# Four buffers and a second DMA queue for the weight preparation of an attention and channel-mix layer on 8 cores

## The edit

The stage gets four load buffers and four cast buffers. Loads of even blocks stay on GpSimd's queue, those of odd blocks go to SyncE's; each waits for the work on the block four before. Each load buffer has a semaphore of its own. The stores stay on GpSimd's queue, and a cast still waits for the store of the block two before. The small bias rows are loaded between SyncE's weight loads. Beside that, the preparation for the first query tile, which is one token wide, gets four PSUM tiles where it had two.

```diff
@@ -166,8 +166,8 @@
 
             with ExitStack() as psc:
                 EP = psc.enter_context
-                wld = [EP(nc.sbuf_tensor(f"wld{i}", [128, D], F32)) for i in range(2)]
-                wcs = [EP(nc.sbuf_tensor(f"wcs{i}", [128, D], BF16)) for i in range(2)]
+                wld = [EP(nc.sbuf_tensor(f"wld{i}", [128, D], F32)) for i in range(4)]
+                wcs = [EP(nc.sbuf_tensor(f"wcs{i}", [128, D], BF16)) for i in range(4)]
                 be1 = EP(nc.psum_tensor("be1", [1, 512], F32))
                 be2 = EP(nc.psum_tensor("be2", [1, 512], F32))
 
@@ -179,14 +179,22 @@
                 store_first = 3 * NB
 
                 t_dG, t_pe, t_dv, t_st = {}, {}, {}, {}
+                sem_of = {}
                 cw = [dWs[0].v, dWs[1].v]
+                cx = [dXs[0].v, dXs[1].v]
                 ct = [dTs[0].v, dTs[1].v]
                 cp, cv = pe0, dv0 + 2
                 for wi, wn in enumerate(wplan):
                     for c2 in range(NB):
                         gi = wi * NB + c2
-                        cw[gi % 2] += 16
-                        t_dG[gi] = cw[gi % 2]
+                        if gi % 2 == 0:
+                            cw[(gi // 2) % 2] += 16
+                            t_dG[gi] = cw[(gi // 2) % 2]
+                            sem_of[gi] = dWs[(gi // 2) % 2]
+                        else:
+                            cx[(gi // 2) % 2] += 16
+                            t_dG[gi] = cx[(gi // 2) % 2]
+                            sem_of[gi] = dXs[(gi // 2) % 2]
                         if wn in ("wq", "wk", "wv"):
                             cp += 2
                         t_pe[gi] = cp
@@ -204,43 +212,59 @@
 
                 bias_dS = {}
 
+                def emit_ffn_store(g, gi):
+                    g.wait_ge(dv.sem, t_dv[gi])
+                    wi, c2 = gi // NB, gi % NB
+                    dTs[gi % 2].inc(g.dma_start(wfd[wplan[wi]][c2], wcs[gi % 4][:]), 16)
+                    assert dTs[gi % 2].v == t_st[gi]
+
+                @blk.gpsimd
+                def _(g):
+                    for wi, wn in enumerate(wplan):
+                        for c2 in range(NB):
+                            gi = wi * NB + c2
+                            if gi % 2 == 0:
+                                if gi >= 4:
+                                    g.wait_ge(dv.sem, t_dv[gi - 4])
+                                    g.wait_ge(pe.sem, t_pe[gi - 4])
+                                ins = g.dma_start(
+                                    wld[gi % 4][:], w_in[wn].rearrange(
+                                        "(b p) d -> b p d", p=128)[c2])
+                                sem_of[gi].inc(ins, 16)
+                                assert sem_of[gi].v == t_dG[gi]
+                            if gi - 2 >= store_first:
+                                emit_ffn_store(g, gi - 2)
+                    for gi in (7 * NB - 2, 7 * NB - 1):
+                        emit_ffn_store(g, gi)
+
                 @blk.sync
                 def _(sy):
                     sy.wait_ge(dS.sem, dS.v)
                     dS.inc(sy.dma_start(rowA[:], b_in["bo"][0:1, 0:512]), 16)
                     dS.inc(sy.dma_start(rowB[:], b_in["bo"][0:1, 512:1024]), 16)
                     bias_dS["bo"] = dS.v
-                    prev_done = dv0 + 2
-                    for wn in ("wq", "wk", "wv"):
-                        sy.wait_ge(dv.sem, prev_done)
-                        sy.wait_ge(dS.sem, dS.v)
-                        dS.inc(sy.dma_start(rowA[:], brow_d[wn][0:1, 0:512]), 16)
-                        dS.inc(sy.dma_start(rowB[:], brow_d[wn][0:1, 512:1024]), 16)
-                        bias_dS[wn] = dS.v
-                        prev_done = t_dv[{"wq": 0, "wk": 1, "wv": 2}[wn] * NB + NB - 1]
-
-                def emit_ffn_store(g, gi):
-                    g.wait_ge(dv.sem, t_dv[gi])
-                    wi, c2 = gi // NB, gi % NB
-                    dTs[gi % 2].inc(g.dma_start(wfd[wplan[wi]][c2], wcs[gi % 2][:]), 16)
-                    assert dTs[gi % 2].v == t_st[gi]
-
-                @blk.gpsimd
-                def _(g):
+                    rows_after = {7: ("wq", dv0 + 2), 15: ("wk", t_dv[7]),
+                                  23: ("wv", t_dv[15])}
                     for wi, wn in enumerate(wplan):
                         for c2 in range(NB):
                             gi = wi * NB + c2
-                            if gi >= 2:
-                                g.wait_ge(dv.sem, t_dv[gi - 2])
-                                g.wait_ge(pe.sem, t_pe[gi - 2])
-                            dWs[gi % 2].inc(g.dma_start(
-                                wld[gi % 2][:], w_in[wn].rearrange(
-                                    "(b p) d -> b p d", p=128)[c2]), 16)
-                            assert dWs[gi % 2].v == t_dG[gi]
-                            if gi - 2 >= store_first:
-                                emit_ffn_store(g, gi - 2)
-                    for gi in (7 * NB - 2, 7 * NB - 1):
-                        emit_ffn_store(g, gi)
+                            if gi % 2 == 1:
+                                if gi >= 4:
+                                    sy.wait_ge(dv.sem, t_dv[gi - 4])
+                                    sy.wait_ge(pe.sem, t_pe[gi - 4])
+                                ins = sy.dma_start(
+                                    wld[gi % 4][:], w_in[wn].rearrange(
+                                        "(b p) d -> b p d", p=128)[c2])
+                                sem_of[gi].inc(ins, 16)
+                                assert sem_of[gi].v == t_dG[gi]
+                            if gi in rows_after:
+                                rwn, rgate = rows_after[gi]
+                                sy.wait_ge(dv.sem, rgate)
+                                dS.inc(sy.dma_start(rowA[:],
+                                                    brow_d[rwn][0:1, 0:512]), 16)
+                                dS.inc(sy.dma_start(rowB[:],
+                                                    brow_d[rwn][0:1, 512:1024]), 16)
+                                bias_dS[rwn] = dS.v
 
                 @blk.tensor
                 def _(t):
@@ -250,14 +274,14 @@
                             continue
                         for c2 in range(NB):
                             gi = wi * NB + c2
-                            t.wait_ge(dWs[gi % 2].sem, t_dG[gi])
+                            t.wait_ge(sem_of[gi].sem, t_dG[gi])
                             if c2 == 0 and wi > 0:
                                 t.wait_ge(dv.sem, t_dv[wi * NB - 1])
                             t.matmul(be1[0:1, :], bet_sb[:, c2:c2 + 1],
-                                     wld[gi % 2][:, 0:512],
+                                     wld[gi % 4][:, 0:512],
                                      start=(c2 == 0), stop=(c2 == NB - 1))
                             mm = t.matmul(be2[0:1, :], bet_sb[:, c2:c2 + 1],
-                                          wld[gi % 2][:, 512:1024],
+                                          wld[gi % 4][:, 512:1024],
                                           start=(c2 == 0), stop=(c2 == NB - 1))
                             pe.inc(mm, 2)
 
@@ -269,20 +293,20 @@
                     for wi, wn in enumerate(wplan):
                         for c2 in range(NB):
                             gi = wi * NB + c2
-                            v.wait_ge(dWs[gi % 2].sem, t_dG[gi])
+                            v.wait_ge(sem_of[gi].sem, t_dG[gi])
                             if wn in ("wq", "wk", "wv"):
                                 v.wait_ge(pe.sem, t_pe[gi])
                                 gsrc = gamq_sb if wn == "wq" else gam_sb
-                                ins = v.tensor_scalar(wsb[wn][:, c2, :], wld[gi % 2][:],
+                                ins = v.tensor_scalar(wsb[wn][:, c2, :], wld[gi % 4][:],
                                                       gsrc[:, c2:c2 + 1], None, AX.mult)
                             else:
                                 if gi - 2 in t_st:
                                     v.wait_ge(dTs[gi % 2].sem, t_st[gi - 2])
                                 if wn == "wvf":
-                                    ins = v.tensor_scalar(wcs[gi % 2][:], wld[gi % 2][:],
+                                    ins = v.tensor_scalar(wcs[gi % 4][:], wld[gi % 4][:],
                                                           0.5, None, AX.mult)
                                 else:
-                                    ins = v.tensor_copy(wcs[gi % 2][:], wld[gi % 2][:])
+                                    ins = v.tensor_copy(wcs[gi % 4][:], wld[gi % 4][:])
                             ch(v, dv, ins)
                             if wn in ("wq", "wk", "wv") and c2 == NB - 1:
                                 scl = 0.125 if wn == "wq" else 1.0
@@ -760,8 +784,8 @@
 
             with ExitStack() as prosc:
                 xtp = [prosc.enter_context(nc.psum_tensor(f"xtp{i}", [128, 512], F32))
```

(4 more changed lines are left out.)

## The program it belongs to

```python
def attn(seq, ln_gamma, ln_beta, Wq, bq, Wk, bk, Wv, bv, Wo, bo, mu):   # seq: (2, 8192, 1024) f32, 16 heads of 64
    x = (seq - mean) / sqrt(var + 1e-6) * ln_gamma + ln_beta
    q, k, v = heads(x @ Wq.T + bq), heads(x @ Wk.T + bk), heads(x @ Wv.T + bv)
    s = einsum('bhqd,bhkd->bhqk', q, k) / 8
    s = sigmoid(s - mu) * exp(s)
    s = s / sum(s, -1)
    return einsum('bhqk,bhkd->bqhd', s, v).reshape(b, s, 1024) @ Wo.T + bo

def ffn(x, W_r, W_k, W_v, mu_r, mu_k):
    x_prev = shift_by_one_token(x)
    r = sigmoid((mu_r * x + (1 - mu_r) * x_prev) @ W_r.T)
    k = (mu_k * x + (1 - mu_k) * x_prev) @ W_k.T
    return r * (square(relu(k)) @ W_v.T)

x = layernorm(x + attn(x, ...))
x = layernorm(x + ffn(x, ...))
```

## Baseline

| | |
|---|---|
| time, median of 2 runs | 6755.72 us (6731.39 and 6780.06) |
| profiled execution: time, span of the slowest core | 6722.95 us, 6721.4 us |
| spans of the 8 cores | 6701.8 to 6721.4 us |
| busy: PE, DVE, ACT, POOL | 4722.2, 3569.0, 4600.6, 837.2 us |
| 20 to 100 us: PE busy, granted clock, DMA | 50.85 of 80 us, 0.71, 114 GB/s |
| 100 to 200 us: PE busy, granted clock, DMA | 11.32 of 100 us, 0.54, 201 GB/s |

### One profiled run, no edit

One profiled execution on the slowest core, in us unless ns is written; L12 is line 12 of the kernel. 1 busy time (PEld: TensorE's weight loads), 2 busy tenths in 40 slices (PEclk: granted clock), 3 DMA queues, 4 the chain that ended last, 5 costly groups with the idle time before them and its releaser, 6 DMA issues.

```text
span 6721.4 us, 68614 instructions; the slowest of 8 cores (6701.8 to 6721.4 us)
## 1 busy us (share of the span) xinstructions
PE 4722.2 (70%) x15172; PEld 1254.7 (19%) x15252; DVE 3569.0 (53%) x3930; ACT 4600.6 (68%) x5573; POOL 837.2 (12%) x1568
## 2 busy tenths in 40 slices
PE   4387777767777776777777677777767777775544
PEld 0133333541111111111111111111111111111212
DVE  2233333336666665666666566666656666665342
ACT  0111111769999995999999599999959999994111
POOL 1233444220000000000000000000000000000111
PEclk6688888555555556555555655555565555556767
DMA  4322222431111111111111111111111111111111
GB/s 142 122 67 75 79 82 75 120 110 32 32 32 31 31 32 42 31 32 32 31 31 32 42 32 32 31 32 31 31 43 32 32 32 31 31 32 34 63 63 63
DMA packets 182633, 332.78 MB, mean 50 GB/s; under 512 B 37354, under 2 KB 119274, under 8 KB 182260
## 3 DMA queue, kind: packets, MB, share of 16 engines
q0 software_dynamic: 77696, 199.85, 9.5%
q1 hardware_dynamic: 104564, 128.54, 6.7%
HBM read 277.39 MB, written 50.86 MB: 49 GB/s over the span
## 4 chain that ended last, share of the span: by engine, by line
ACT 47%; PE 20%; DVE 14%; issue 13%; DMA 4%; POOL 2%; DVEq 1%; ACTq 0%; POOLq 0%; SPq 0%
ACT tbf L791 35%; ACT ebf L794 11%; DVE wbf L908 5%; PE pr_ps L1218 3%; PE pjp L474 3%; PE o_ps L892 2%; PE ktp L524 2%; PE st_ps L860 2%; DVE dinvb L925 1%; POOL vd L507 1%; PE o_ps L896 1%; PE pp L1018 1%; PE trp L438 1%; PE ktp L569 1%; PE o_ps L872 1%
## 5 line engine op out<-in xcount | busy, mean ns | idle before, releaser
L908 DVE SCALAR_TENSOR_TENSOR wbf<-tbf,ebf 128x1024 bf16<-128x1024 bf16 (+1 forms) x2560 | 2592.2, 1014 | 1812.4 <-ACT ebf L794 1747.0
L791 ACT ACTIVATE tbf<-st_ps,mubc 128x1024 bf16<-128x1024 f32 (+1 forms) x2560 | 2950.1, 1152 | 349.4 <-PE st_ps L864 217.5
L794 ACT ACTIVATE ebf<-st_ps,ln2b 128x1024 bf16<-128x1024 f32 (+1 forms) x2560 | 2958.4, 1156 | 0.0
L892 PE MATMUL o_ps<-wbf,vbx 128*65 128x512 bf16 (+1 forms) x2560 | 1330.7, 520 | 1131.6 <-DVE wbf L908 1102.7
L896 PE MATMUL o_ps<-wbf,vbx 128*65 128x512 bf16 (+1 forms) x2560 | 1380.6, 539 | 0.0
L860 PE MATMUL st_ps<-qt_sb,ktb 64*128 64x512 bf16 (+1 forms) x2560 | 1302.1, 511 | 84.3 <-ACT ebf L794 75.0
L864 PE MATMUL st_ps<-qt_sb,ktb 64*128 64x512 bf16 (+1 forms) x2560 | 1317.1, 517 | 0.0
L824 POOL DMA_DIRECT2D ktb<-ktd x640 | 344.1, 538 | 4353.6 <-PE st_ps L864 4276.7
L892 PEld LDWEIGHTS o_ps<-wbf,vbx 128*65 128x65 bf16 x2560 | 334.7, 131 | 2207.0 <-issue 2177.4
L860 PEld LDWEIGHTS st_ps<-qt_sb,ktb 64*128 64x128 bf16 x2560 | 254.1, 100 | 1711.3 <-issue 1686.6
L634 ACT ACTIVATE stv<-stv,epsA 128x4 f32<-128x4 f32 x16 | 4.8, 297 | 585.4 <-DVE stv L648 585.4
(11 more groups left out here) (191 smaller groups left out, 2590.3 us busy)
## 6 DMA issues: line engine op xcount, KB each, us to landing
vbx<-vd SPq DMA_DIRECT2D x640, 132.0 KB, 2.1
ktb<-ktd POOLq DMA_DIRECT2D x640, 128.0 KB, 2.4
xg<-xkv SPq DMA_DIRECT2D x64, 512.0 KB, 3.6
vd<-vev POOLq DMA_DIRECT2D x512, 33.0 KB, 2.7
ktd<-ktev POOLq DMA_DIRECT2D x128, 128.0 KB, 2.0
woh_sb<-wos POOLq DMA_DIRECT2D x80, 128.0 KB, 2.5
xq<-xkv SPq DMA_DIRECT2D x16, 512.0 KB, 5.8
wch<-wrs POOLq DMA_DIRECT2D x32, 256.0 KB, 3.3
```

The source lines that it names most:

```text
L791: ac.inc(s.activation(tbuf[k % WBUF][:].rearrange("p (h w) -> p h w", h=2)[:, :, 0:W], srcv, AF.Tanh, bias=mubc[:], scale=0.5))
L794: a2.inc(s.activation(ebuf[k % WBUF][:].rearrange("p (h w) -> p h w", h=2)[:, :, 0:W], srcv, AF.Exp, bias=ln2b[:], scale=1.0))
L892: tn.matmul(o_ps[par][0][0:65, 0:W], vb[c2 % 4][:, 132 * j:132 * j + 65], wbuf[k2 % WBUF][:, 0:W], start=(k2 == 0), stop=(k2 == KS - 1))
L908: s1.inc(v.scalar_tensor_tensor(vw(wbuf[k % WBUF][:]), vw(tbuf[k % WBUF][:]), 1.0, vw(ebuf[k % WBUF][:]), op0=AX.add, op1=AX.mult))
```

## Forecast, written ahead of the run

Savings in the weight preparation, the first 3.4% of the span, should come off the end one for one: 20 us of TensorE waits plus 8 us of casts and stores, 6755.7 - 28 = 6728 us, range 6690 to 6765 us.

## Measured

New time over old: 0.9919, so faster.

| | time, median | range, runs |
|---|---|---|
| before | 6731.7 us | 6721.8 to 6780.06, 10 |
| after | 6682.72 us | 6672.94 to 6720.81, 11 |

The ratio of after to before is 0.9919, 95% interval 0.9896 to 0.9942. The kernel became 49.0 us faster, clear of the noise and well inside 2%. Two more executions of after are on record, 6682.46 and 6741.66 us; with them its median stays the same. The profiled execution of after took 6720.81 us, the longest of the 11. Its stages show where the time went, and its span has to be read with that in mind.

A forecast was written before the change was run, and what follows sets the result against it.

The forecast's parts named there:

- The waits of TensorE: Up to the first cast-only block: four buffers let 28 of TensorE's 45.7 us of waits go; 20 us were taken.
- The matmuls' own time: Up to the first cast-only block: 73.8 us busy; denser matmuls may get a lower clock, so 20 us, not 28.
- The casts and stores: From the first cast-only block to the last store: a load's issue leaves the cycle, 16 pairs x 0.5 us = 8 us.
- another way: Cast and store part: stores may land sooner, no longer queued behind every load; 5.5 us a pair, total 6713 us.
- The base: Whole kernel before the change: 6755.7 us was the start of the sum; its two runs were 49 us apart.
- The strongest case against: Cast part: second-queue loads crowd the stores, 2.5 us more on 16 pairs, 40 us less 20 us gained, 6776 us.
- The rest of the kernel: Attention, most of the time: no reason in the diff to change; new PSUM tiles serve a one-token-wide preparation using two.

## Review

### Why the time fell by 49 us where 28 us were forecast

**The main cause.** The gain comes from the four load buffers: a load starts two blocks earlier. With all loads back on GpSimd's queue and the four buffers kept, the kernel took 6671.14 us against 6730.12 us before, ratio 0.9899 (0.9866 to 0.9932). With two load buffers and the two queues it took 6742.87 us, ratio 1.0016 (0.9994 to 1.0039), no gain, although it had the four cast buffers and the four PSUM tiles. In the profiles the weight preparation ends at 176.1 us where it ended at 230.2 us (medians of the eight cores), 54.1 us earlier, and the measured medians differ by 49.0 us. Of the 54.1 us, 24.3 us are shorter waits of TensorE, 14.5 us are bias matmuls that run faster, and 12.9 us come from the casts and stores; 2.4 us are left unassigned.

**The waits of TensorE: right.** The forecast was that 28 of the 45.7 us in which TensorE waited could go, as a load may start two blocks earlier. Over the eight cores the idle time ahead of the bias matmuls fell from a median of 48.0 to 23.7 us, so 24.3 us went. On core 7, 23.8 us stayed: 9.8 us for the first load, two handovers of the bias tiles at 3.7 us, and 6.6 us of shorter waits, which the forecast did not count.

**The matmuls' own time: the step that failed.** The sum kept 73.8 us of matmuls as they were, and took 8 us off the gain for fear that denser matmuls would be granted a lower clock. The opposite happened. By the median of the eight cores the 96 matmuls were busy 69 us before and 54.6 us after, so the missing term is 14.5 us, and its sign was guessed wrong. The trace of before already had it. TensorE on core 4, 18 to 31 us, before:

```profile
18.52 1.02 PE L256 MATMUL be<-wld,bet_sb 128*1 128x512 f32 x2 [3.69 <-DMA wld<-wq]
19.38 1.87 PE L259 MATMUL be<-wld,bet_sb 128*1 128x512 f32 x2
...
22.98 1.02 PE L259 MATMUL be<-wld,bet_sb 128*1 128x512 f32 x2
26.65 1.86 PE L256 MATMUL be<-wld,bet_sb 128*1 128x512 f32 x2 [2.65 <-DMA wld<-wq]
28.31 1.69 PE L259 MATMUL be<-wld,bet_sb 128*1 128x512 f32 x2
29.84 1.02 PE L256 MATMUL be<-wld,bet_sb 128*1 128x512 f32 x2
```

A group (x2, one matmul of the program) takes 1.02 us or nearly twice that. Behind the wait of 2.65 us two groups are slow and the third is fast again. The slow ones can also begin a group late: behind the wait of 3.69 us the first took 1.02 us and the second 1.87 us. TensorE on core 7, after:

```profile
26.53 1.02 PE L280 MATMUL be<-wld,bet_sb 128*1 128x512 f32 x2
27.39 1.02 PE L283 MATMUL be<-wld,bet_sb 128*1 128x512 f32 x2
32.10 1.86 PE L280 MATMUL be<-wld,bet_sb 128*1 128x512 f32 x2 [3.69 <-DVE bqe L320]
...
38.30 1.02 PE L280 MATMUL be<-wld,bet_sb 128*1 128x512 f32 x2
```

and its stretches on either side of that wait, with the granted clock in the third column from the right:

```profile
24.80:28.50 3.70, 3.59 (x8) 0.60 (x8) 0.75 (x1) 0.00 (x0) 0.33 (x1) 1.00 0.81 258
...
32.00:35.60 3.60, 3.50 (x5) 0.62 (x6) 0.00 (x0) 0.00 (x0) 0.00 (x0) 0.50 0.50 159
```

Before the wait the clock is 1.00, the 2.4 GHz level, behind it 0.50, the 1.2 GHz level; from 38.30 us on a group takes 1.02 us again. Not every wait does this: behind one of 2.02 us, at 24.82 us, the group took 1.02 us. And in the first stretch the recorded clock does not fit the durations: it stands at 1.00 from 9.8 to 13.4 us on this core, where the groups took 1.87 and 1.91 us. The change halves the waits, and many of the slow groups go with them: the granted clock of core 7 up to the end of this part was 0.91, against 0.82 before. To test it, ten filler matmuls were put behind every second block of the kernel before, in the waits, with the loads left as they were. The mean of the bias matmuls on core 7 fell from about 0.80 to 0.63 us, and the granted clock of this part rose from 0.82 to 0.95. The Trainium skill, TensorE: Matmul & The Clock Gate, under HAM oscillation, describes a matmul kernel in which waits for DMA between short bursts of matmuls drop the clock each time. The trace of before agrees for a wait for DMA, by the granted clock of 0.52 behind the 2.65 us on core 4:

```profile
26.60:29.80 3.20, 3.15 (x4) 0.45 (x5) 0.00 (x0) 0.00 (x0) 0.00 (x0) 0.52 0.53 164
```

In after the wait of 3.69 us was one for VectorE, and the clock behind it was 0.50.

The clock alone is not the gain, though. With the fillers the kernel took 6733.48 us, ratio 0.9997 (0.998 to 1.0013), and the last bias matmul started 4.1 us earlier. It took the earlier loads for the faster matmuls to count: the part with the bias matmuls became 40.5 us shorter, of which shorter waits are 24.3 us and faster matmuls 14.5 us; 1.7 us of this part are left unassigned.

**The casts and stores: right in kind, too small.** The forecast took 0.5 us off each of 16 pairs, 8 us in all, since a load's issue leaves the cycle of cast, store and the wait for the store two back. The part became 12.9 us shorter, from 112.7 to 99.8 us. That the wait sets the pace in the changed kernel is shown: with a cast waiting for the store four back instead, the same part took 82 us and the casts waited for loads. What was off is the size. The second queue is not needed for it: with all loads on one queue and four buffers the part took 93.5 us, shorter still. There the store went out 1.25 us after the cast's start, against 1.83 us before, so 16 x 0.58 = 9 us come from the load's issue that is no longer ahead of the store; the other 10 of the 19.2 us are not accounted for in full. On core 7 the stores' median time to landing was 4.2 to 4.8 us with one queue and four buffers, 4.5 to 4.7 us after, and 4.6 to 4.9 us before, so stores that landed sooner are a part of it by this profile. (The forecast named this as another way, with 6713 us; by its own terms that sum gives 6714 us. Its reason, that the stores no longer queue behind every load, is not borne out: on core 7 they landed soonest in the kernel with all loads on their queue.) Why stores land a little later beside loads from a second queue was not tested.

**The base.** The forecast of 6728 us started from 6755.7 us, the median of two runs of before. Ten runs gave 6731.7 us. Of the 45 us between 6728 and 6682.7 us, 24 us are this base and 21 us the gain that was too small; the range ended at 6690 us, 7 us above the time. It took both: 6755.7 us less the measured 49 us, or 6731.7 us less the forecast 28 us, lies inside the range.

**The strongest case against.** It said that loads on a second queue would crowd the stores, up to 6776 us. The profiles have the cast part longer with two queues: with two load buffers it took 119 us against 112.7 us, and with four 99.8 us against 93.5 us with one queue. But each of these is one profiled execution; the 119 us lie between four cores at 110 us, shorter than before, and four at 127 us; and for whole kernels the intervals of after (0.9896 to 0.9942) and of one queue (0.9866 to 0.9932) overlap. It is not settled whether the second queue costs time.

**The rest of the kernel: right.** Attention took the same time (4954.8 and 4959.7 us on core 0). The four PSUM tiles for the one-token query tile weren't tried alone; that tile has a single block of tokens, which uses two of them, and the kernel with two load buffers and two queues had them and was no faster. The projections in between varied from one profiled execution to the next, from 922 to 949 us by the median of the cores, and the kernel before with filler matmuls had 940 us, so the change is not needed for a longer time there. In the profile of after the granted clock was 0.74 on core 7 from 400 to 550 us, against 0.88 before, and the longer projections took back about half of the 54 us in that execution, the longest of 11. The median of the runs kept 49 us of them.

### What to carry to other kernels

Where an engine waits for loads in a two-buffer ring, give the ring more buffers before you give the loads another queue; here four buffers on one queue gave at least as much as the whole change. When waits between short bursts of matmuls go away, count the matmuls anew, and not at the busy time of the stage as it was: here groups started 0.86 us apart at a granted clock of 1.00 and 1.66 to 1.70 us apart at 0.50. And read a change of 50 us stage by stage over all cores: two single spans of 6.7 ms differed by 2 us where the medians differed by 49.

### What was not expected of the hardware

- Filler matmuls in the waits lifted the granted clock of the part with the bias matmuls from 0.82 to 0.95 on core 7, and brought 4.1 us in 111 us.
- With the same transfers, DMA moved 213 GB/s in the cast part before (core 7, 118 to 230 us), 251 GB/s after, and 288 GB/s with the cast waiting for the store four back. The busy DMA share was 0.74, 0.80 and 0.82: a share of 0.80 was no sign that the transfers were the limit.
- With two load buffers and two queues, the cast part took 110 us on cores 2 to 5 and 127 us on cores 0, 1, 6 and 7 of the same execution. The cause is open.
